# Layer 0 attention: the next norm's transposes one run later, value halves earlier; the beta add ahead of the first expert's weight halves

## The edit

In the attention the norm's transposes and their two halves are issued at r = 1, behind the value products of that run, instead of at the end of r = 0. On ScalarE the copy of the projected output and the values' high half come first in a run, and the exponential stands between the first and the second read-out of projections. On VectorE the values' low half comes ahead of the sums. In the expert layer gamma and beta are loaded by ScalarE's queue, and GpSimd adds beta, then splits the first expert's weights, then zeroes the accumulator.

```diff
@@ -713,17 +713,15 @@
         @block.sync
         def _(sp):
             router_sync(sp, r, w["f0_wr"], w["f0_br"])
-            sp.dma_start(gamma[:, :], w["f0_gamma"].partition_broadcast(128)).then_inc(s["affine"], 16)
-            sp.dma_start(beta[:, :], w["f0_beta"].partition_broadcast(128)).then_inc(s["affine"], 16)
             load_expert_weights(sp, m.sem, m.raw, w["f0_w"], E)
 
         @block.gpsimd
         def _(pool):
-            pool.memset(m.acc[:, :], 0.0).then_inc(m.sem["zeroed"], 1)
-            split_weights_lo(pool, m.sem, m.w_hi, m.w_lo, m.raw, 0, 0)
             pool.wait_ge(s["affine"], 32)
             x = g.x[:, :].rearrange("p (t d) -> p t d", d=D)
             pool.tensor_tensor(x, x, beta[:, :].unsqueeze(1).to_broadcast([128, B, D]), ALU.add).then_inc(s["x_beta"], 1)
+            split_weights_lo(pool, m.sem, m.w_hi, m.w_lo, m.raw, 0, 0)
+            pool.memset(m.acc[:, :], 0.0).then_inc(m.sem["zeroed"], 1)
             dense_gpsimd(pool, m, E)
             ln_gpsimd(pool, g, z)
 
@@ -735,6 +733,8 @@
 
         @block.scalar
         def _(act):
+            act.dma_start(beta[:, :], w["f0_beta"].partition_broadcast(128)).then_inc(s["affine"], 16)
+            act.dma_start(gamma[:, :], w["f0_gamma"].partition_broadcast(128)).then_inc(s["affine"], 16)
             router_scalar(act, r, "pair_bias")
             dense_scalar(act, g, m, ACT.Relu, E)
 
@@ -2092,6 +2092,8 @@
                     project_out(done)
                 if 0 <= R - 2 < RUNS:
                     weigh(R - 2)
+                if r == 1 and 0 <= done - 1:
+                    norm_turn_tensor(pe, g, e, g.rows, bank(g, Y0), done - 1)
                 if pair < PAIRS - 1:
                     for m in groups_in(r)[:2]:
                         project(pair + 1, m)
@@ -2101,8 +2103,6 @@
                     project(pair + 1, groups_in(r)[2])
                 if r == 3 and 0 <= done:
                     turn_y(done)
-                if r == 0 and 0 <= done - 1:
-                    norm_turn_tensor(pe, g, e, g.rows, bank(g, Y0), done - 1)
                 if R == RUNS + 1:
                     project_out(PAIRS - 1)
                     turn_y(PAIRS - 1)
@@ -2189,22 +2189,24 @@
             for R in range(RUNS + 5):
                 pair, r = divmod(R, PAIR_RUNS)
                 done = pair - 1
-                if pair < PAIRS - 1:
-                    for m in groups_in(r)[:2]:
-                        read_out(pair + 1, m)
-                if R < RUNS:
-                    exponentials(R)
                 if r == 2 and 0 <= done:
                     copy_y(done)
                 if 0 <= R - 2 < RUNS:
                     out_hi(R - 2)
+                if r == 1 and 0 <= done - 1:
+                    norm_hi_scalar(act, g, e, bank(g, Y0), done - 1)
+                if pair < PAIRS - 1:
+                    read_out(pair + 1, groups_in(r)[0])
+                if R < RUNS:
+                    exponentials(R)
+                if pair < PAIRS - 1:
+                    read_out(pair + 1, groups_in(r)[1])
                 if 0 <= R - 1 < RUNS:
                     copy_turned(R - 1)
                 if pair < PAIRS - 1:
                     read_out(pair + 1, groups_in(r)[2])
                 if r == 0 and 0 <= done - 1:
                     norm_rows_scalar(act, e, g.x, g.rows, done - 1)
-                    norm_hi_scalar(act, g, e, bank(g, Y0), done - 1)
                 if R == RUNS + 1:
                     copy_y(PAIRS - 1)
                     norm_rows_scalar(act, e, g.x, g.rows, PAIRS - 1)
@@ -2279,13 +2281,13 @@
                     shift(R)
                 if r == 0 and 0 <= done - 1:
                     norm_rows_vector(dve, e, g.x, g.rows, done - 1)
+                if 0 <= R - 2 < RUNS:
+                    out_lo(R - 2)
+                if r == 1 and 0 <= done - 1:
+                    norm_lo_vector(dve, g, e, bank(g, Y0), done - 1)
                 if R < RUNS:
                     total(R)
                     invert(R)
-                if 0 <= R - 2 < RUNS:
-                    out_lo(R - 2)
-                if r == 0 and 0 <= done - 1:
-                    norm_lo_vector(dve, g, e, bank(g, Y0), done - 1)
                 if r == 3 and 0 <= done:
                     add_y(done)
                 if R == RUNS + 1:
```

## The program it belongs to

```python
x = x + xattn0(layernorm(x), ctx, ctx, mask, Wq, Wk, Wv, Wo, bo)   # 16 heads of 64, softmax over 128 keys
x = x + ffn0(layernorm(x), Wr, br, W1, b1, W2, b2, gamma, beta)    # 8 experts of 512, top 2
# ffn0: tgt2 = sum over experts of gate * (relu(t @ W1.T + b1) @ W2.T + b2)
#       return layer_norm(t + tgt2) * gamma + beta
```

## The kernel as it stood

| | before |
|---|---|
| time, median of 3 (us) | 1401.12 |
| lowest, highest (us) | 1399.97, 1408.11 |
| the profiled execution: its time, its span (us) | 1413.72, 1411.9 |
| its granted TensorE clock, mean | 0.897 |
| busy: TensorE matmul, VectorE, ScalarE, GpSimd (us) | 1187.0, 908.1, 684.4, 419.0 |

### Its profile

The page is one execution under the profiler, slowest core; times in us unless marked ns, Lnnn a source line. Parts: engine busy times, 40 slices in busy tenths (PEclk is TensorE's granted clock), DMA queues, the critical chain, the costliest instruction groups (busy, mean ns, idle before and its releaser), DMA issues. The chain is left out here.

```text
span 1411.9 us, 22000 instructions
## 1 busy us (share of the span) xinstructions
PE 1187.0 (84%) x7643; PEld 845.9 (60%) x7681; DVE 908.1 (64%) x1764; ACT 684.4 (48%) x1235; POOL 419.0 (30%) x447
## 2 busy tenths in 40 slices
PE   4888888758999973999967977996699999979967
PEld 3677777646777752444445544564476677636655
DVE  5665555637888888322257884565588888845656
ACT  4555555425777841322225643453255555445525
POOL 4222222213333331000013552563123223135621
PEclk9999999967999995999958997897699999969968
DMA  4000000000000000000000000001000000000001
GB/s 143 1 1 1 1 1 1 1 25 28 28 29 16 0 1 10 0 1 1 1 17 12 17 17 3 1 3 36 13 17 32 16 16 1 0 12 2 2 16 30
DMA packets 16600, 19.58 MB, mean 14 GB/s; under 512 B 6784, under 2 KB 12800, under 8 KB 16512
## 3 DMA queue, kind: packets, MB, share of 16 engines
q1 hardware_dynamic: 15936, 16.32, 4.0%
q10 hardware_dynamic: 576, 2.10, 0.4%
HBM read 17.36 MB, written 1.05 MB: 13 GB/s over the span
## 5 line engine op out<-in xcount | busy, mean ns | idle before, releaser
L988 DVE TENSOR_TENSOR f_h_lo<-f_h,f_h_hi 128x512 fp32r<-128x512 f32 x128 | 124.5, 973 | 22.0 <-ACT f_h_hi L921 18.8
L623 DVE TENSOR_TENSOR f_h_lo<-f_h,f_h_hi 128x512 fp32r<-128x512 f32 x144 | 118.6, 863 | 26.2 <-ACT f_h_hi L602 25.9
L1802 DVE TENSOR_REDUCE a_top<-psum 128x8 f32<-128x1024 f32 x64 | 78.4, 1224 | 85.7 <-PE psum L1565 85.7
L913 ACT ACTIVATE f_silu<-psum 128x512 f32<-128x512 f32 x128 | 76.0, 594 | 88.3 <-PE psum L69 88.3
L593 ACT ACTIVATE f_h<-psum,f_bias 128x512 f32<-128x512 f32 x144 | 97.7, 687 | 40.2 <-PE psum L69 39.8
L1968 POOL TENSOR_TENSOR a_probs<-a_probs,a_rden 128x1024 f32<-128x1024 f32 x32 | 60.7, 1896 | 189.0 <-DVE a_rden L2245 189.0
L67 PE MATMUL psum<-f_h_hi,f_w_hi 128*128 128x512 f32 (+1 forms) x272 | 109.5, 402 | 5.6 <-DVE f_h_lo L988 5.0
L981 DVE TENSOR_TENSOR f_h<-f_silu,psum 128x512 f32<-128x512 f32 x128 | 87.4, 683 | 35.6 <-ACT f_silu L913 34.1
L68 PE MATMUL psum<-f_h_lo,f_w_hi 128*128 128x512 f32 (+1 forms) x272 | 106.6, 392 | 0.0
L69 PE MATMUL psum<-f_h_hi,f_w_lo 128*128 128x512 f32 (+1 forms) x272 | 106.2, 390 | 0.0
L1695 ACT ACTIVATE a_probs_t<-psum 128x1024 f32<-128x1024 f32 x64 | 65.5, 1023 | 78.7 <-PE psum L1581 78.7
(11 more groups left out here) (308 smaller groups left out, 3129.6 us busy)
## 6 DMA issues: line engine op xcount, KB each, us to landing
f_raw<-in_f_w SPq DMA_DIRECT2D x9, 514.5 KB, 3.6
f_raw<-in_f_w SPq DMA_DIRECT2D x8, 544.0 KB, 3.4
a_qk<-in_a_w ACTq DMA_DIRECT2D x4, 512.0 KB, 7.6
f_raw<-in_f_w SPq DMA_DIRECT2D x8, 192.0 KB, 2.3
x_rows<-in_x SPq DMA_DIRECT2D x4, 256.0 KB, 9.9
ctxt<-in_ctx_t SPq DMA_DIRECT2D x4, 256.0 KB, 9.4
out_x<-x_rows SPq DMA_DIRECT2D x1, 1024.0 KB, 5.1
a_probs_t<-in_pick_expert SPq DMA_DIRECT2D x1, 512.0 KB, 3.6
```

The lines of the kernel that those rows point to most:

```text
L623: dve.tensor_tensor(m.h_lo[q][:, h], m.h[q][:, h], m.h_hi[q][:, h].bitcast(F32), ALU.subtract).then_inc(s[f"h_lo{q}"], 1)
L988: dve.tensor_tensor(m.h_lo[q][0:size, h], m.h[q][0:size, h], m.h_hi[q][0:size, h].bitcast(F32), ALU.subtract).then_inc(s[f"h_lo{q}"], 1)
```

## Expected

The prediction took TensorE to set the pace in layer 0's attention, with idle gaps and a slow clock behind them. Gains of 17 + 3 + 4 + 2.5 = 26.5 us gave 1374 us, range 1361 to 1388.

## On the chip

The edit saved 2.7% of the run time.

| | before | after |
|---|---|---|
| time, median (us) | 1400.87 | 1364.99 |
| lowest, highest (us) | 1399.97, 1408.11 | 1360.12, 1365.61 |
| the profiled execution: time, span (us) | 1413.72, 1411.9 | 1360.12, 1358.3 |
| mean granted clock | 0.897 | 0.911 |

The ratio is 0.9725 with a 95% interval of 0.9686 to 0.9765: 36 us faster, where 27 were forecast.

What follows compares the result with a forecast made beforehand.

Steps and rivals of the forecast that it cites:

- The norm's transposes: Attention, pairs 2 to 6: moving them removes nearly all the TensorE gap and slow clock; 19 us less about 2, 17 us.
- The value halves: Attention: value products wait 8.1 us for low halves; reordering on VectorE and ScalarE saves half, 4 us.
- Pair 7: Last pair of the attention, with no projections to fill with: put at 3 us of gain.
- The beta add: Expert layer's start: earlier add takes a 3.3 us wait off the gates' path, first low weights 1 us later; 2.5 us.
- The feared side: High halves hold ScalarE, 1 us in each of 32 runs; beta add delays weight split, 4 us: 1419 us; chance 0.03.

## Looking back

### Why the prediction was right in the time and wrong in one term

**The time.** 1374 us was forecast, within 1361 to 1388, and 1365 us was measured: faster, inside the range, 9 us beyond the forecast and 4 us from the range's edge. One term of the sum was 11 to 15 us too small, and it was the width of the range that took this up. The main cause of the 36 us is double: the norm's transposes no longer leave TensorE idle and its clock low, and the halves into which the value products are split no longer close a ring over three engines, a chain of waits that comes back to where it began and is longer than TensorE's work. (A run is one of the 32 steps of eight heads; four runs make a pair of sequences.) With the transposes alone put back the kernel took 1388.0 us (23.0 more); with the order of the halves alone put back it took 1384.0 us (19.0 more).

**The norm's transposes: 17 us, about right.** The prediction took the difference between a pair with them and one without, 3.9 us, five times, less 2 us. The kernel with this part and the earlier beta add (GpSimd's, of beta to x), without the new order of the halves, took 1384.0 us beside 1402.8 us for the kernel before, 18.8 us less; this holds the beta add and a share of the last pair as well, for which the prediction had 2.5 and 3 us. Some luck is in the size: the two pairs compared differ by 0.5 us without any gap (27.33 and 26.83 us in the changed kernel), which made the difference too small, and the trace is of an execution 13 us above the median, which may have made it too large. The mechanism held: a gap of about 2.8 us, and behind it a granted clock of 0.50, which is 1.2 GHz, for about 6 us in pair 3 of the kernel before (133 to 139 us). In the traces a pair's mean clock is 0.90 in pairs 3 to 6 of the kernel before, 0.94 where the transposes alone are put back, and 1.00 in the changed kernel. The Trainium skill's page "TensorE: Matmul & The Clock Gate", section "HAM oscillation — how this bites in real kernels", tells of a wait that recurs between stretches of matmuls and sends the clock back each time; the trace agrees, once in each pair that has the transposes, with value products of 1.97 instead of 1.09 us behind the gap.

**The value halves: 4 us, wrong.** This is the step that failed. The prediction said that TensorE sets the pace, took the 8.1 us that value products were recorded to wait for low halves, and counted half, without a reason. Measured were 14.7 us with this part and the beta add alone (1388.0 beside 1402.8) and 19.0 us when it alone was undone. TensorE did not set the pace: an ordinary run of 6.48 us was a ring of value products, two projections, two read-outs, exponential, sums, reciprocal, low half and the next value products, while TensorE's own work in such a run is 5.79 us, the length it has now. The row was at hand: TensorE was busy for 27.77 of pair 1's 30.32 us at a full clock, 2.55 us idle where no norm stood; it is now busy for 27.33 of 27.33. The recorded waits were worth their full length: in pair 1 they are 3.0 us, and the pair lost 3.0 us. The sum also left out that the output projections waited for low halves, another 3.3 us between 60 and 269 us (busy, mean ns | idle before, releaser):

```profile
L67 PE MATMUL psum<-a_o_hi,a_w_hi 128*128 128x256 f32 x48 | 14.1, 294 | 3.3 <-DVE a_o_lo L2250 3.3
```

A wait that ends a ring is worth the difference of the ring and the work, in each of its turns, and not the one releaser's entry halved.

**Which edit opened it.** Mostly the high half's place ahead of the exponential on ScalarE: with ScalarE's old order alone the loss was 20.0 us, with the exponential alone moved back none (1364.4 us). Two copies that come once in a pair moved with the high half and were not tried apart. The low half's place ahead of the sums is worth less, 6.2 us. These do not add up to the whole order's 19.0 us, since one new order beside the other's old one builds another ring: with ScalarE's old order it runs through high half, low half, sums, maximum, shift and exponential.

**Pair 7: 3 us.** From VectorE's first maximum of this last pair to the attention's end the traces show 46.1 us before and 40.5 after, 5.6 less. It was 43.5 us with the transposes alone put back and 42.9 with the order of the halves alone put back, so both have a share. No run tried it alone, and the trace before is of a long execution.

**The beta add: 2.5 us.** With it put back the kernel took 1366.8 us, 1.8 more, but its executions (1362.6 to 1369.1) overlap with those of the changed kernel (1360.1 to 1365.6), and against the kernel before, measured beside each, the ratios are the same (0.9723 and 0.9725). So the times do not settle it. The wait that the prediction named did go: a comparison of the router on VectorE takes 0.29 instead of 3.55 us. What it left out is the router's bias, which came 2.44 us later with gamma and beta loading at the same time from another queue. In the traces the last gate value ends 24.0 and 24.3 us behind the attention's last transposes in the two kernels with the old start, and 23.5 to 23.7 in the six with the new one: some half a microsecond is left on the gates' path. From the same transposes to the kernel's end it is 1103.3 and 1103.4 against 1096.7 to 1100.6 us, one execution each; this points to a gain of a few us, but where the rest of it arises is not shown.

**The feared side**, high halves that hold up ScalarE until the value products are there, did not come. The high half does hold ScalarE for the value products, 33.1 us in 32 runs, but ScalarE has that time to spare.

**Open.** Alone, the two causes bring 18.8 and 14.7 us, with the beta add in both; together they bring 36. Part of the difference is seen in pair 2, where the kernel before and the one with the transposes alone put back ran at nearly the same clock (0.95 and 0.94): there the new order of the halves brought 1.9 us (32.91 to 30.99), and with the transposes out of the way 3.1 us (29.92 to 26.84). The gap ahead of the transposes had hidden some of the waits for low halves, 1.7 us in pair 2 against 3.0 in pair 1. The kernel before spreads from 1399 to 1413 us over its executions, and in its trace pair 2 took 32.9 us at a clock of 0.95 where pairs 3 to 6 took 34.2 at 0.90, so the slow stretch behind the gap is not always equally long; in pair 3 it was about 6 us, and about 3 us with the transposes alone put back. That this makes the spread is argued, not shown.

### What to carry to other kernels

Where engines work in program order on a pipeline of runs, compare the run's period with the busiest engine's own work at full clock; if the period is longer, follow the waits until they come back to the same instruction, and price an edit by the whole difference in every turn. Then move off that ring what does not belong in it: an operation whose input is long ready stands ahead of one that waits for this run's work. An order changed on one engine alone can close another ring, so the orders of two engines are tried together.

### What the runs showed of the hardware

A VectorE operation on 128 x 128 values that takes 0.29 us alone took 3.25 to 3.55 us beside GpSimd's add and ended with it; moved, the add did the same to a copy of five columns, 3.25 instead of 0.17 us. The Trainium skill's page "SBUF — State Buffer", section "Who interferes with whom", says that VectorE and GpSimd share a pair of ports as an exclusive lock, and that the instruction that issues later is blocked fully; the trace agrees.

With two broadcast loads of 64 KB issued from ScalarE's queue before and beside it, the router's bias, a load of 4 KB, landed 5.0 instead of 2.6 us after its issue, and VectorE waited 6.94 instead of 4.50 us for it. On the sync queue the two loads had stood behind the bias; whether the queue or the order counts was not tried.
